# Both attentions: transposes of the probabilities ahead of the weighing products within each frame

### What does this kernel compute?

```python
x = x + 0.5 * ffn_layer(layernorm(x))   # attention below, then a 32-expert top-4 FFN
x = x + mid_attention(layernorm(x))
x = x + 0.5 * ffn_layer(layernorm(x))
# ffn_layer: 16 query heads of 64, 4 key/value heads, rotary, window of 128, a sink per head
logits = where(mask, -inf, q @ k.T / sqrt(64))
attn = exp(logits - logaddexp(logsumexp(logits), sink));  y = attn @ v
# mid_attention: 16 heads of 8 (4 semantic + 4 rotary dims for q, k), one null key and value, causal
scores = qs @ ks.T * sem_scale + qg @ kg.T * geo_scale
probs = softmax(where(mask, scores, -1e9));  out = probs @ v_full
```

### What does the change do?

In each frame TensorE now gives the transposes of the probabilities before the weighing product; before, it gave them after it. The builder asks for the side banks in that same order, so the bank numbers and the waits that come with them can differ too. The order on the other engines is the same text as before.

```diff
@@ Layer.frame @@
+        if frame.unit(lag):
+            k, s = frame.unit(lag)
+            self.turned[k, s] = [self.bank_for("turn_p0", ("pT_ready", UNITS * k + s + 1))]
+            if s // 4 % 2:
+                self.turned[k, s].append(
+                    self.bank_for("turn_p1", ("pT1_ready", UNITS // 2 * k + 4 * (s // 8) + s % 4 + 1)))
         if frame.unit(lag + 1):
             k, s = frame.unit(lag + 1)
             if ffn:
...
                 self.result[k, s // 4] = self.bank_for("result", ("yraw_ready", 4 * k + s // 4 + 1))
-        if frame.unit(lag):
-            k, s = frame.unit(lag)
-            self.turned[k, s] = [self.bank_for("turn_p0", ("pT_ready", UNITS * k + s + 1))]
-            if s // 4 % 2:
-                self.turned[k, s].append(
-                    self.bank_for("turn_p1", ("pT1_ready", UNITS // 2 * k + 4 * (s // 8) + s % 4 + 1)))
@@ TensorE, run @@
                     if frame.unit(0):
                         scores(k, s, 1)
+                    if frame.unit(L.lag):
+                        k, s = frame.unit(L.lag)
+                        turn_probs(k, s)
                     if frame.unit(L.lag + 1):
                         k, s = frame.unit(L.lag + 1)
                         use = frame.weigh
                         weigh(k, s, use)
-                    if frame.unit(L.lag):
-                        k, s = frame.unit(L.lag)
-                        turn_probs(k, s)
                     take(L, frame.steps[1:], front_step, tail_step)
```

### Where does the old version spend its time?

The page is one execution under the profiler, slowest core; times in us unless marked ns, Lnnn a source line. Parts: engine busy times, 40 slices in busy tenths (PEclk is TensorE's granted clock), DMA queues, the critical chain, the costliest instruction groups (busy, mean ns, idle before and its releaser), DMA issues.

```text
span 1254.3 us, 24969 instructions
## 1 busy us (share of the span) xinstructions
PE 1013.5 (81%) x7836; PEld 737.2 (59%) x7836; DVE 829.3 (66%) x2028; ACT 559.1 (45%) x2140; POOL 578.1 (46%) x731
## 2 busy tenths in 40 slices
PE   2799999999828992699999989999999998297760
PEld 2476666766526882355556556766667665176650
DVE  3788888886534553477777787888888865233434
ACT  0356555556503330365555554565555565032210
POOL 1425555554460004565556323245555444547772
PEclk9899999999968996799999998999999999699985
DMA  9122223110014551000000011222231100133314
GB/s 262 51 79 82 81 79 109 56 51 25 19 36 108 144 133 48 24 21 20 18 18 18 2 43 43 79 81 82 81 107 57 50 25 19 45 90 97 96 52 167
DMA packets 95709, 84.59 MB, mean 67 GB/s; under 512 B 15256, under 2 KB 78373, under 8 KB 95584
## 3 DMA queue, kind: packets, MB, share of 16 engines
q1 hardware_dynamic: 67200, 56.42, 14.9%
q0 software_dynamic: 9216, 17.34, 4.4%
q10 hardware_dynamic: 19168, 9.25, 2.7%
HBM read 39.22 MB, written 24.91 MB: 51 GB/s over the span
## 4 chain that ended last, share of the span: by engine, by line
PE 61%; DVE 12%; issue 8%; POOL 7%; DMA 5%; SPq 4%; ACT 4%; POOLq 0%; DVEq 0%
PE ps L886 11%; PE ps L841 8%; PE ps L903 7%; PE ps L771 7%; PE ps L868 6%; PE ps L805 5%; PE ps L793 3%; POOL answers L1774 3%; PE ps L986 3%; PE ps L833 3%; ACT prob L1468 2%; SPq L724 2%; DVE shift L1159 2%; PE ps L914 2%; DVE xn L1086 2%
## 5 line engine op out<-in xcount | busy, mean ns | idle before, releaser
L1468 ACT ACTIVATE prob<-ps,shift 128x128 f32<-128x128 f32 (+1 forms) x768 | 311.8, 420 | 134.0 <-DVE shift L1159 133.2
L1159 DVE TENSOR_REDUCE shift<-ps 128x4 f32<-128x512 f32 (+1 forms) x192 | 182.6, 951 | 54.7 <-PE ps L841 25.0
L886 PE MATMUL ps<-tb,prob 128*128 128x128 f32 x1152 | 172.4, 286 | 0.6 <-ACT prob L1468 0.5
L1164 DVE COPY pT<-ps 128x512 f32<-128x512 f32 x192 | 131.7, 686 | 46.8 <-PE ps L886 46.7
L886 PEld LDWEIGHTS ps<-tb,prob 128*128 128x128 f32 x1152 | 124.2, 142 | 65.1 <-issue 60.9
L1468 ACT ACTIVATION_READ_ACCUMULATOR prob<-ps,shift 128x1 f32 x768 | 158.3, 206 | 0.0
L1692 POOL DMA_INDIRECT routed<-row_out,row_at x128 | 130.3, 1018 | 25.4 <-issue 22.5
L903 PE MATMUL ps<-pT,v 128*64 128x256 f32 x768 | 112.2, 398 | 11.3 <-issue 8.7
L841 PE MATMUL ps<-keyT,qT 64*128 64x256 f32 (+1 forms) x1024 | 120.0, 353 | 0.0
L1497 ACT ACTIVATE yraw<-ps 128x256 f32<-128x256 f32 x128 | 49.1, 383 | 157.9 <-PE ps L903 157.9
L1774 POOL DMA_INDIRECT answers<-yraw,qT x96 | 93.9, 978 | 52.1 <-issue 27.4
(11 more groups left out here) (167 smaller groups left out, 1812.9 us busy)
## 6 DMA issues: line engine op xcount, KB each, us to landing
swapped<-rot_b SPq DMA_DIRECT2D x160, 128.0 KB, 2.1
qT<-routed SPq DMA_DIRECT2D x192, 68.0 KB, 1.9
shared<-in_w_up SPq DMA_DIRECT2D x32, 256.0 KB
by_block<-yraw ACTq DMA_DIRECT2D x24, 256.0 KB, 2.3
shared<-in_w_down SPq DMA_DIRECT2D x32, 128.0 KB
shared<-answers SPq DMA_DIRECT2D x8, 512.0 KB, 6.7
routed<-nothing ACTq DMA_DIRECT2D x1, 2244.0 KB, 11.4
routed<-row_out,row_at POOLq DMA_INDIRECT x128, 2.4
```

The source lines that it names most:

```text
L886: last = pe.transpose(ps[:, BANK_SIDE + bank, h * P:(h + 1) * P], prob[:, s % 4, h, c * P:(c + 1) * P], ident)
L1159: dve.tensor_reduce(shift[:, lt % 2, 4 * g:4 * g + 4], score_view(L, s, lt), AX.X, ALU.max, negate=True)\
L1164: dve.tensor_copy(pT[:, s % 2, 0, :], ps[:, BANK_SIDE + L.turned[k, s][0][0], :]).then_inc(S["pT_ready"], 1)
L1468: last = act.activation(prob[:, s % 4, h, 0:keys(lt)], score_view(L, s, lt)[:, h, :], ACT.Exp, bias=shift[:, lt % 2, one:one + 1], accum_o ...
```

### How long did it take before?

| | |
|---|---|
| median of three runs | 1250.86 us (1246.56 to 1255.33) |
| profiled execution | 1256.5 us, span 1254.3 us |
| busy in the span: TensorE / VectorE / ScalarE / GpSimd | 81% / 66% / 45% / 46% |
| TensorE busy, first ffn attention, 180 to 220 us | 37.64 of 40 us, granted clock 1.00 |
| TensorE busy, middle attention, 660 to 700 us | 35.65 of 40 us, granted clock 0.98 |
| TensorE busy, middle attention, 740 to 780 us | 35.61 of 40 us, granted clock 0.91 |
| share of TensorE in the chain that ended last | 61% (VectorE 12%, issue 8%, ScalarE 4%) |

### What was expected?

TensorE was taken to bound both kinds of attention, so only its idle few per cent could move. From 1251 us, less 7 (middle) and 1 (ffn), plus 5 (ffn loop), came 1248 us, range 1233 to 1265.

### Faster or slower?

Change in run time: +3.1%.

The kernel got slower: 1288.09 us (1286.23 to 1291.30, four runs) against 1248.71 us (1244.70 to 1255.33) beside it, a ratio of 1.0307 with an interval of 1.0273 to 1.0341. The measured time lies outside the predicted range.

What follows compares the result with a forecast made beforehand.

Steps and rivals of the forecast that it cites:

- The step that failed: Middle attention: part of the gain comes back as waits for side banks that the same VectorE copies free; no separate size.
- a gain of 1 us: Ffn attention: the weighing products' wait for VectorE's copy is only 2.3 us there; 1 us gained.
- Loss by the loop through the exponentials: Ffn attentions: later weighing product delays ScalarE's copy, exponentials and next transposes; one frame in eight of 128 loses 0.3 us: 5 us.
- Gain in the middle attention: Middle attention: transposes placed first fill the weighing products' waits for VectorE's copy, 21.3 us in all; 7 us gained.
- the term of the long waits: Middle attention: seven long waits of the weighing products give about 0.5 us each, 3.5 us.
- the short ones: Middle attention: some twenty short waits of the weighing products give perhaps 0.3 us each, 6 us.
- The strongest way to the other side: Loop binds in half the ffn frames by 0.5 us each, 32 us less 8 gained: 1275 us; slower by over 1%: 0.22.

### Why was the prediction wrong?

The forecast was 1248 us, between 1233 and 1265. The kernel went from 1248.7 to 1288.1 us.

**The main cause was left out of the sum.** The loss is in the two ffn attentions, and the new plan of PSUM banks, which says which bank each step is given, is enough to produce all of it. The builder's model gives each request the bank that it thinks free first. A weighing product counts 1.0 us plus 1.0 us until its bank is read out, transposes 0.65 us plus 1.5 us. With the weighing product first (at time 0) its bank is free at 2.0 us and that of the transposes at 3.15 us, so of these two the next side step gets the weighing product's bank, which ScalarE empties in 0.38 us while TensorE is busy with the transposes. With the transposes first their bank is free at 2.15 us and the other at 2.65 us, so of the two the next side step gets the transposes' bank. In the first ffn attention 13 side steps next in line got the bank of the same frame's transposes, against 0 before. Another 24 side steps, projections from the normalized tokens, got the bank of the transposes one frame earlier, against 1 before; all of the 24 had the bank of a weighing product then. VectorE empties that bank, behind its rotations and row maxima, and projections that need no transposes stand and wait for it. What shows it is the run in which only the banks were given out in the new order and TensorE kept its old order: 1300.4 us, a ratio of 1.038 with an interval of 1.034 to 1.043, the ffn attentions longer by 20.5 and 23.5 us (in the changed kernel by 20.3 and 24.5), and the waits of TensorE's side steps for that copy up from 2.5 to 25.8 us in 290 us. In the other direction only part comes back: with everything as changed and only the model's hold of transposes in the ffn attentions at 3.0 us instead of 1.5, the time fell from 1288 to 1264.4 us and the waits for that copy were gone.

**The step that failed** was the one on side banks. The prediction took them as a small part that "comes back" from the gain in the middle attention, and gave the ffn attentions a gain of 1 us and a loss of 5 us, though the diff has one half for the engine's order and one for the banks. The half for the banks had no term in the ffn attentions; by itself it made them 44 us longer.

**Loss by the loop through the exponentials: right in kind, too small, and not the main cause.** The prediction said that the later weighing product delays ScalarE's copy, that the exponentials behind it are late, and that the next transposes wait: about 16 frames at 0.3 us, 5 us. The trace shows 34 such waits, 11.0 us. With the exponentials moved ahead of that copy these waits were all but gone (0.7 us in the first ffn attention) and the time was 1293.4 us; that run had new waits for other copies of ScalarE, so what the loop costs by itself stays open.

**The order has a cost of its own in the ffn attentions, beyond the banks' mistake.** The two ffn attentions together grew by 44.0 us with the new banks alone and by 44.8 us with new banks and new order. With the new order they still grew by 35.1 us when nearly every bank request followed the same last reader as before (1274.0 us in all), and by 22.0 us with the longer hold of the transposes' banks (1264.4 us). So the costs do not add, and taking the bad banks away gives back 10 to 23 of the 44.8 us. The traces name waits for the exponentials and for the copy of the weighed result among what is left, but waits are not all of it: over 310 us of the changed kernel's first ffn attention TensorE was busy for 283.3 us, against 273.2 us in 290 us before, with as many products recorded (2306 and 2308) and a granted clock of 0.99 in both. No run separates these, and their shares stay open.

**Gain in the middle attention: right in kind, half in size.** The prediction counted 7 us: transposes fill the waits of the weighing products for VectorE's copy, 3.5 us in seven long waits and 6 us in some twenty short ones, less a part for side banks. Measured by itself the change there makes the kernel 1.2% faster (1238.7 us, interval of the ratio 0.983 to 0.992), and that attention took 230.6 instead of 246.6 us. In the trace of the kernel before the products themselves wait only seven times, six of 1.9 us and one of 9.9; the shorter waits there are of their weight loads (23 waits in all, 7 after the change), beside which other products run. Each of the seven became 1 us shorter, twice what was counted, and all of them together 6.9 us (21.3 to 14.4). That this is near the 7 us forecast is in part luck: the term of the long waits was half of what was measured, and the short ones were no waits of the products. Most of the rest came from the clock, which the sum left out. TensorE was busy for 224.4 us of this attention before and for 216.6 us after the change, with as many products recorded (1714 and 1716). After one such long wait two score products (L868) of the kernel before took 1.92 us, and after the shorter wait at that place they take 1.13 us; the granted clock in the 7.5 us around these places was 0.77 and 1.00. Over 200 us of this attention it rose from 0.96 to 1.00, and L868, which runs only here, is busy 105.5 us in place of 110.0. The lower level is 1.2 GHz, the upper 2.4. The Trainium skill's page "TensorE: Matmul & The Clock Gate", section "HAM oscillation — how this bites in real kernels", describes waits after which the next products run on the throttled clock and counts that as a cost beside the wait itself; this trace agrees, by the 1.92 and 1.13 us above.

**The strongest way to the other side** was put at 1275 us: the loop through the exponentials binds in half of the 128 ffn frames by 0.5 us each. The side was the right one, the mechanism not: such waits came 34 times, by 0.3 us each.

### What carries over to other kernels?

When the order of two producers is swapped and a planner hands out their buffers in program order, price the two halves apart: who reads each buffer, how late in that engine's order, and which step gets the buffer next. The waits of side steps for VectorE's copy of the transposes (28.1 us in the changed kernel, 5.1 before), whose result they do not read, were waits for a buffer, here a PSUM bank; the name of the released tile alone does not tell this. The Trainium skill's page "Perfetto Trace Analysis", section "Optimizing Tensor Performance", says that independent groups of matmuls should rotate through PSUM banks so that the evacuation of one overlaps the next; here rotation alone did not do it, as the same rotation in another order, with next steps on the banks that VectorE empties late, cost 47 us. And a producer that feeds a fast copy can be followed by work on other banks. The transposes behind the weighing product were such a cover: with the weighing product last and next steps on its bank, they waited 7.6 us for its copy in 290 us.

### What did the runs show that was not expected?

Halving a wait of TensorE can be worth more than the wait: waits of the weighing products for VectorE's copy that shrank by 6.9 us in all (six of them from 1.9 to 0.9 us, the seventh from 9.9 to 8.9) go with an attention that is 15 us shorter (246.6 to 231.6 us), with the granted clock at 1.00 instead of 0.96 over 200 us of it. And the same swap of bank requests can cost 20 us in one attention and nothing in another: with the banks alone changed, the ffn attentions grew by 20.5 and 23.5 us, and the middle one took 244.6 us against 246.6.
